# Set-up merged into the dense stage, and slot writes and reads written out with direct index columns

## The chip, the cores and the metric

The kernel runs on one core of one Trainium2 chip. The metric is the device time of one execution in microseconds (us), as the median of several runs. The engines are TensorE (PE), VectorE (DVE), ScalarE (ACT), GpSimd (POOL) and SyncE (SP), each with an instruction stream of its own; they meet through semaphores. Transfers run on 16 DMA engines, and are issued by SP, ACT or POOL.

## The reference

Two graph networks run one after the other on 50000 nodes of 128 features, with 25000 edges sorted by destination:

```python
h = relu(layernorm(x))
h1 = relu(h @ sw1 + segment_sum((h @ w1[type])[src], dst) + h) + b1
x = x + h1 @ sw2 + segment_sum((h1 @ w2[type])[src], dst) + b2
h = relu(layernorm(x))
x = x + gnn2(h)   # three layers: segment_sum(h[src] + edge, dst) @ W, bias, degree scaling
```

## The kernel before

Most nodes have no incoming edge, so the work is split. The program has seven stages, one after the other, each a block with an all-engine barrier at its end.

**`setup`** loads the index arrays by rows (98 partitions, SP, L237 to L241) and the weights (ACT, L259 to L267). DVE turns the indices into floats, compares neighbours and makes the masks; PE transposes four arrays into columns of 128 edges (L367); DVE copies them out as `dst_col`, `end_idx`, `ends_idx`, `odd_col`. POOL builds constants and writes the identity table `row_of_node` (L292). PE, DVE and SP also make and store the in-degree of each edge's node (`count_f`).

**`dense_and_slots`** does two things at once. The *dense loop* is a pipeline over 98 groups of 512 nodes: SP loads a group of `x` (L460), DVE takes the statistics, ACT normalises, PE transposes and multiplies by `sw1` and `sw2`, and SP stores four tables per group (L472); 7 turns of 14 groups, the first two written out and the others in a loop. Beside it, *POOL* first writes for each edge tile the row numbers of its slots into `row_of_node` (196 "puts", L643, 128 four-byte writes each), waits until all have landed, and then reads the rows back by source node (196 "gets", L659). Both go by groups of seven: POOL first copies the seven index columns to a small buffer `id_now` (L638, L655), and for puts the rows to `row_now` (L639); after a group of gets it copies the seven results into `state_idx` (L650). The copies stand there because the loop's counter picks the columns. At the end DVE makes `slot_idx` (L534 to L538).

**`relational`** runs twice (gathers, type matrices, sums by destination), and **`conv`** three times; `conv` of layer 3 gathers with `state_idx` columns directly from code that is written out (L1096).

Semaphore waits that the prediction speaks of: a group of puts waits for the landing of the group two before it (`slots_put[h]`), and the first get for that of all puts.

Of the kernel before, what the change touches and what calls it, by code (L numbers as in the profile page):

```python
# [24 lines left out]
P = 128  # L25
# [67 lines left out]
class Program:  # L93
# [25 lines left out]
    def build(self):  # L119
        nc = self.nc  # L120
        with ExitStack() as ctx:
# [19 lines left out]
            self.slot_row = sb("slot_row", [P, TILES], I32)  # L141
# [7 lines left out]
            self.setup()  # L149
# [15 lines left out]
    def setup(self):  # L165


        nc, ins = self.nc, self.ins
        with ExitStack() as ctx:
            def sb(name, shape, dt=F32):  # L170
                return ctx.enter_context(nc.sbuf_tensor(name, shape, dt))

            sems = []

            def sem(name):
                sems.append(nc.alloc_semaphore(name))
                return sems[-1]

            dst_r = sb("dst_r", [HALF, 2, P], I32)
            next_r = sb("next_r", [HALF, 2, P], I32)  # L180
            src_r = sb("src_r", [HALF, 2, P], I32)
            typ_r = sb("typ_r", [HALF, 2, P], I32)
            half_i = sb("half_i", [HALF, 2, P], I32)
            odd_i = sb("odd_i", [HALF, 2, P], I32)
            dst_rf = sb("dst_rf", [HALF, 2, P])
            next_rf = sb("next_rf", [HALF, 2, P])
            end_rf = sb("end_rf", [HALF, 2, P])
            inner = sb("inner", [HALF, 2, P])
            src_rf = sb("src_rf", [HALF, 2, P])
            prev_r = sb("prev_r", [HALF, 2, P], I32)  # L190
            prev_rf = sb("prev_rf", [HALF, 2, P])
            joins_r = sb("joins_r", [HALF, 2, P], U8)
            pair_r = sb("pair_r", [HALF, 2, R // 2, P], U8)
            odd_rf = sb("odd_rf", [HALF, 2, P])

            dst_q = sb("dst_q", [P, TILES], I32)
            prev_q = sb("prev_q", [P, TILES], I32)
            dst_qf = sb("dst_qf", [P, TILES])
            prev_qf = sb("prev_qf", [P, TILES])
            same_q = sb("same_q", [P, TILES])  # L200
            ones_q = sb("ones_q", [P, TILES])
            count_q = sb("count_q", [P, TILES])
            firsts = sb("firsts", [P, P])
            later = sb("later", [P, P])
            reach = sb("reach", [P, P])
            carried = sb("carried", [P, P])
            carry = sb("carry", [P, 1])
            in_first = sb("in_first", [P, TILES])
            count_all = sb("count_all", [P, TILES])
            joined = sb("joined", [P, TILES])  # L210
            node_ids = sb("node_ids", [P, NP // P], I32)
            cols_ps = [ctx.enter_context(nc.psum_tensor(f"cols_ps{i}", [P, 512], F32)) for i in range(6)]

            dst_loaded, edges_loaded, weights_loaded = sem("dst_loaded"), sem("edges_loaded"), sem("weights_loaded")
            ident_set, ready_rows, cols_done = sem("ident_set"), sem("ready_rows"), sem("cols_done")
            dve = sem("setup_dve")
            firsts_set, firsts_done, reach_set, carry_done = (
                sem("firsts_set"), sem("firsts_done"), sem("reach_set"), sem("carry_done"))
            rows_stored, count_set, count_stored, ids_set, ids_stored, later_set, ones_set, flip_set = (
                sem("rows_stored"), sem("count_set"), sem("count_stored"), sem("ids_set"), sem("ids_stored"),  # L220
                sem("later_set"), sem("ones_set"), sem("flip_set"))
            ctx.callback(self.free, sems)
            block = ctx.enter_context(nc.Block())

            def rows(a):
                return a.rearrange("(i q f) -> q i f", i=2, q=HALF)

            def bc(a):
                return a.rearrange("(a c) -> a c", a=1).broadcast_to([P, P])

            dst_line = ins["dst_line"]

            @block.sync
            def _(sp):
                for to, of, loaded in ((dst_r, ins["dst"], dst_loaded), (next_r, ins["dst_next"], dst_loaded),
                                       (src_r, ins["src"], edges_loaded), (typ_r, ins["typ"], edges_loaded)):
                    sp.dma_start(to[:, :, :], rows(of)).then_inc(loaded, 16)  # L237
                sp.dma_start(dst_q[:, :], dst_line[1:EP + 1].rearrange("(p j) -> p j", p=P)).then_inc(edges_loaded, 16)
                sp.dma_start(prev_q[:, :], dst_line[0:EP].rearrange("(p j) -> p j", p=P)).then_inc(edges_loaded, 16)

                sp.dma_start(prev_r[:, :, :], rows(ins["dst_prev"])).then_inc(edges_loaded, 16)  # L241

                sp.wait_ge(ready_rows, 1)
                sp.dma_start(rows(self.dst_f), dst_rf[:, :, :]).then_inc(rows_stored, 16)
                sp.dma_start(rows(self.joins_row), joins_r[:, :, :]).then_inc(rows_stored, 16)
                sp.dma_start(self.pairs.rearrange("(i q) r f -> q i r f", i=2), pair_r[:, :, :, :]).then_inc(rows_stored, 16)
                sp.wait_ge(count_set, 1)
                sp.dma_start(self.count_f.rearrange("(p j) -> p j", p=P), count_all[:, :]).then_inc(count_stored, 16)
                sp.wait_ge(count_stored, 16)
                sp.wait_ge(rows_stored, 3 * 16)  # L250
                sp.wait_ge(weights_loaded, 15 * 16)

            @block.scalar
            def _(act):

                act.wait_ge(dst_loaded, 2 * 16)
                for to, of in ((self.sw1, ins["sw1"]), (self.sw2, ins["sw2"]), (self.gw[0], ins["W0"]),
                               (self.gw[1], ins["W1"]), (self.gw[2], ins["W2"])):
                    act.dma_start(to[:, :], of).then_inc(weights_loaded, 16)  # L259
                act.dma_start(self.w1[:, :, :], ins["w1"].rearrange("r c o -> c r o")).then_inc(weights_loaded, 16)  # L260
                act.dma_start(self.w2[:, :, :], ins["w2"].rearrange("r c o -> c r o")).then_inc(weights_loaded, 16)
                for to, of in ((self.b2, ins["b2"]), (self.gb[0], ins["g0"]),
                               (self.gb[1], ins["g1"]), (self.gb[2], ins["g2"])):
                    act.dma_start(to[:, :], bc(of)).then_inc(weights_loaded, 16)
                act.dma_start(self.b1_col[:, :], ins["b1"].rearrange("(c a) -> c a", a=1)).then_inc(weights_loaded, 16)
                for i in range(3):
                    act.dma_start(self.gb_row[0:1, i, :], ins[f"g{i}"].rearrange("(a c) -> a c", a=1)).then_inc(weights_loaded, 16)  # L267

            @block.gpsimd
            def _(pool):  # L270
                pool.memset(self.ident[:, :], 0.0).then_inc(ident_set, 1)
                pool.memset(self.eps[:, :], EPS)
                pool.memset(self.ones[:, :], 1.0).then_inc(ones_set, 1)
                pool.wait_ge(ident_set, 1)
                pool.affine_select(out=self.ident[:, :], in_=self.ident[:, :], compare_op=ALU.not_equal, fill=1.0,
                                   base=0, pattern=[[-1, P]], channel_multiplier=1).then_inc(ident_set, 1)

                pool.memset(self.flip[:, :], 0.0).then_inc(flip_set, 1)
                pool.wait_ge(flip_set, 1)
                pool.affine_select(out=self.flip[:, :], in_=self.flip[:, :], compare_op=ALU.not_equal, fill=1.0,  # L280
                                   base=1 - P, pattern=[[1, P]], channel_multiplier=1).then_inc(flip_set, 1)

                pool.wait_ge(ones_set, 1)
                pool.affine_select(out=later[:, :], in_=self.ones[:, :], compare_op=ALU.is_gt, fill=0.0,
                                   base=0, pattern=[[1, P]], channel_multiplier=-1).then_inc(later_set, 1)

                pool.iota(self.slot_row[:, :].rearrange("p (g k) -> p g k", k=U), pattern=[[P * U, TILES // U], [1, U]],
                          base=NP, channel_multiplier=U)

                pool.iota(node_ids[:, :], pattern=[[1, NP // P]], base=0, channel_multiplier=NP // P).then_inc(ids_set, 1)  # L290
                pool.wait_ge(ids_set, 1)
# [978 lines left out]
```

## Time and profile before

| | us |
|---|---|
| median of 3 runs | 2773.72 (2771.69 to 2777.95) |
| the profiled execution | 2772.83 |
| its span in the profile | 2771.0 |

| engine | busy us | share of the span |
|---|---|---|
| PE | 1853.7 | 67% |
| DVE | 1717.2 | 62% |
| ACT | 1190.3 | 43% |
| POOL | 2033.7 | 73% |

The profile shows one execution; its own time lies 1.8 us above its span. Busy shares are means over stages with different limits: which engine matters is read from each stage.

### The profile page before, as it was taken

What the parts mean: (1) busy time and instruction counts of PE and PEld (TensorE: products, weight loads), DVE (VectorE), ACT (ScalarE), POOL (GpSimd) and SP (SyncE); (2) the same over time, 40 slices, a digit from 0 to 9 for tenths busy, and PEclk for the clock granted to TensorE, in tenths of its full rate; (3) what the DMA queues carried; (4) which work ended last, traced back from release to release, by engine and by line L of the source; (5) the groups of instructions that cost most, each with busy time, mean ns of one, the idle gap of its engine ahead of it and who ended that gap; (6) DMA issues with size and microseconds to landing.
All of it is one profiled execution on the core that took longest, in us unless ns stands there. A gap on an engine that the chain in (4) does not pass through costs nothing. (4 is left out here: it accounts for less than half of the span.)

```text
span 2771.0 us, 48276 instructions
## 1 busy us (share of the span) xinstructions
PE 1853.7 (67%) x9815; PEld 1546.0 (56%) x9815; DVE 1717.2 (62%) x6277; ACT 1190.3 (43%) x3555; POOL 2033.7 (73%) x2086
## 2 busy tenths in 40 slices
PE   5778789208888888799999975565555544434443
PEld 4556677207777777688888865554455532322322
DVE  7778899306666666588888876666566633333332
ACT  5778899301111111477777763343333321101010
POOL 5767677767777777677777757776777767777777
PEclk9999999659999999899999996766666655555555
DMA  8999988313444443344444436666455432222221
GB/s 190 230 254 260 275 288 300 108 29 119 129 132 132 132 126 120 110 144 156 156 144 150 150 128 202 197 202 182 152 158 158 151 96 77 76 80 75 76 81 49
DMA packets 268355, 413.77 MB, mean 149 GB/s; under 512 B 53468, under 2 KB 141186, under 8 KB 268216
## 3 DMA queue, kind: packets, MB, share of 16 engines
q1 hardware_dynamic: 201906, 325.53, 38.2%
q0 software_dynamic: 62784, 85.13, 11.6%
q10 hardware_dynamic: 3526, 1.64, 0.2%
q8 instruction: 41, 0.67, 0.1%
q14 instruction: 98, 0.80, 0.1%
HBM read 249.81 MB, written 180.46 MB: 155 GB/s over the span
## 5 line engine op out<-in xcount | busy, mean ns | idle before, releaser
L1002 PE MATMUL r_y_ps<-w,r_ht_masked 128*128 128x256 f32 x3136 | 753.7, 384 | 0.0
L1211 PE MATMUL c_t_ps<-ident,state 128*128 128x128 f32 x588 | 251.4, 428 | 560.4 <-DMA state<-h_table,slot_idx 435.8
L1002 PEld LDWEIGHTS r_y_ps<-w,r_ht_masked 128*128 128x128 f32 x3136 | 574.4, 193 | 63.5 <-issue 0.2
L1158 DVE TENSOR_TENSOR_SCAN c_agg_t<-joins,c_agg_t,c_t_ps 128x128 f32<-128x128 uint8 x585 | 279.3, 477 | 527.2 <-PE c_t_ps L1213 518.6
L1100 POOL DMA_INDIRECT state<-h_table,slot_idx x392 | 421.2, 1074 | 139.7 <-issue 95.7
L1211 PEld LDWEIGHTS c_t_ps<-ident,state 128*128 128x128 f32 x588 | 113.1, 192 | 650.0 <-DMA state<-h_table,slot_idx 515.6
L1191 ACT ACTIVATE c_shift<-gb,isd_col 128x128 f32<-128x128 f32 x588 | 179.9, 386 | 447.3 <-DVE c_res L1166 438.3
L1220 PE MATMUL c_p_ps<-gw,c_agg_t 128*128 128x128 f32 x1176 | 342.6, 391 | 3.4 <-DVE c_out_h L1176 3.2
L946 ACT ACTIVATE r_odd<-r_y_ps,odd_col 128x128 f32<-128x128 f32 x392 | 143.7, 367 | 422.3 <-PE r_y_ps L1002 419.8
L1220 PEld LDWEIGHTS c_p_ps<-gw,c_agg_t 128*128 128x128 f32 x1176 | 292.2, 305 | 8.7 <-DVE c_agg_t L1158 4.9
L842 DVE SCALAR_TENSOR_TENSOR r_msg<-r_a_ps,join_col,r_msg 128x128 f32<-128x128 f32 x390 | 136.7, 350 | 252.4 <-PE r_a_ps L995 249.7
L1096 POOL DMA_INDIRECT state<-h_table,state_idx x196 | 212.1, 1082 | 81.1 <-issue 42.7
L1106 POOL DMA_INDIRECT result<-c_out_h,end_idx x196 | 213.9, 1091 | 59.9 <-issue 48.3
L643 POOL DMA_INDIRECT row_of_node<-row_now,id_now x196 | 195.8, 999 | 81.9 <-issue 57.6
L659 POOL DMA_INDIRECT row_got<-row_of_node,id_now x196 | 197.5, 1007 | 75.2 <-issue 53.9
L774 POOL DMA_INDIRECT r_src_h<-p_table,r_idx_now x196 | 197.5, 1008 | 73.9 <-issue 46.3
L776 POOL DMA_INDIRECT r_dst_row<-in_x,r_idx_now x196 | 195.0, 995 | 59.7 <-issue 52.1
L774 POOL DMA_INDIRECT r_src_h<-h_table,r_idx_now x196 | 187.3, 956 | 68.5 <-issue 54.9
L776 POOL DMA_INDIRECT r_dst_row<-p_table,r_idx_now x196 | 187.2, 955 | 59.8 <-issue 44.5
L1213 PE MATMUL c_t_ps<-ident,c_edge 128*128 128x128 f32 x588 | 230.9, 393 | 0.0
L1176 DVE SCALAR_TENSOR_TENSOR c_out_h<-c_p_ps,isd_col,c_res 128x128 f32<-128x128 f32 x588 | 193.2, 330 | 0.2
L1011 PE MATMUL r_t_ps<-ident,r_src_h 128*128 128x128 f32 x392 | 114.2, 292 | 106.9 <-DMA r_src_h<-h_table,r_idx_now 60.4
(131 smaller groups left out, 3972.1 us busy)
## 6 DMA issues: line engine op xcount, KB each, us to landing
h_table<-h_ring SPq DMA_DIRECT2D x196, 256.0 KB
c_edge<-in_edge SPq DMA_DIRECT2D x84, 448.0 KB, 3.7
x_ring<-in_x SPq DMA_DIRECT2D x98, 256.0 KB
p_table<-p_out_ring SPq DMA_DIRECT2D x98, 256.0 KB
result<-res_ring SPq DMA_DIRECT2D x98, 256.0 KB
r_pair_bc<-pairs SPq DMA_DIRECT2D x56, 448.0 KB
c_res<-h_table SPq DMA_DIRECT2D x56, 448.0 KB
h_table<-c_out_h SPq DMA_DIRECT2D x56, 448.0 KB
```

What stands on the lines that cost most here:

```text
L643: pool.indirect_dma_start(self.row_of_node[:, :], bass.IndirectOffsetOnAxis(ap=id_now[:, h, k:k + 1], axis=0), row_now[:, h, k:k + 1], Non ...
L659: pool.indirect_dma_start(row_got[:, h, k:k + 1], None, self.row_of_node[:, :], bass.IndirectOffsetOnAxis(ap=id_now[:, h, k:k + 1], axis=0 ...
L774: pool.indirect_dma_start(src_h[:, j, :], None, src_table[:, :], bass.IndirectOffsetOnAxis(ap=idx_now[:, j, 0:1], axis=0)).then_inc(src_go ...
L776: pool.indirect_dma_start(dst_row[:, j, :], None, dst_table[:, :], bass.IndirectOffsetOnAxis(ap=idx_now[:, j, 1:2], axis=0)).then_inc(dst_ ...
L1002: last = nc.tensor.matmul(y_ps[s][:, 0:2 * P], ht_masked[:, (j - Y) % 7, q, :], w[:, 2 * q:2 * q + 2, :].rearrange("c r o -> c (r o)"), st ...
L1096: pool.indirect_dma_start(state[:, n, :], None, source[:, :], bass.IndirectOffsetOnAxis(ap=idx[:, n:n + 1], axis=0)).then_inc(gathered[n % ...
L1100: pool.indirect_dma_start(state[:, n, :], None, source[:, :], bass.IndirectOffsetOnAxis(ap=idx[:, n:n + 1], axis=0), bounds_check=EP - 1, ...
L1106: pool.indirect_dma_start(self.out[:, :], bass.IndirectOffsetOnAxis(ap=self.end_idx[:, n:n + 1], axis=0), out_h[:, n % RING, :], None, bou ...
L1158: nc.vector.tensor_tensor_scan(along(agg_t[:, s, :], n), along(self.joins[:, n * P:(n + 1) * P], n), along(t_ps[s][:, 0:P], n), agg_t[:, p ...
L1211: nc.tensor.matmul(t_ps[s][:, 0:P], state[:, n, :], self.ident[:, :], start=True, stop=False, is_transpose=True)
L1213: nc.tensor.matmul(t_ps[s][:, 0:P], edge[:, r, :], self.ident[:, :], start=False, stop=True, is_transpose=True).then_inc(t_done, 1)
L1220: nc.tensor.matmul(p_ps[s][:, 0:P], agg_t[:, s, :], w[:, :], start=True, stop=True).then_inc(p_done, 1)
```

## The change

`setup` is gone, and its work stands in `dense_and_slots`. The host lays out `src`, `dst`, the next edge's `dst` and the type by columns, so that PE's transposes fall away. DVE makes `end_idx` ahead of the loop, and the other pieces stand between the first turns of the dense loop (`early`, by step). The degree count comes behind the loop, on DVE and PE. POOL's puts and gets are written out, 196 each, with a column of `end_idx` or of the loaded `src_c` as the index; a ring of 14 semaphores lets put n go when put n - 14 has landed. `slot_idx` is made at the start of `conv` 3.

```diff
@@ pool @@
-                def put(it, h):
-                    g = 2 * it + h
-                    wait_for(pool, slots_put[h], 16 * U * it)
-                    pool.tensor_copy(id_now[:, h, :], self.end_idx[:, bass.ds(g * U, U)])
-                    pool.tensor_copy(row_now[:, h, :], self.slot_row[:, bass.ds(g * U, U)]).then_inc(staged, 1)
...
+                pool.wait_ge(slot_set, 1)
+                pool.wait_ge(end_set, 1)
+                pool.wait_ge(ids_stored, 16)
+                for n in range(TILES):
+                    wait_for(pool, slots_put[n % RING], 16 * (n // RING))
+                    pool.indirect_dma_start(self.row_of_node[:, :], bass.IndirectOffsetOnAxis(ap=self.end_idx[:, n:n + 1], axis=0),
+                                            slot_ids[:, n:n + 1], None, bounds_check=NP - 1, oob_is_err=False).then_inc(slots_put[n % RING], 16)
+                pool.wait_ge(edges_loaded, 2 * 16)
+                for r in range(RING):
+                    pool.wait_ge(slots_put[r], 16 * TURNS)
+                for n in range(TILES):
+                    wait_for(pool, slots_got[n % RING], 16 * (n // RING))
+                    pool.indirect_dma_start(self.state_idx[:, n:n + 1], None, self.row_of_node[:, :],
+                                            bass.IndirectOffsetOnAxis(ap=src_c[:, n:n + 1], axis=0)).then_inc(slots_got[n % RING], 16)
@@ vector @@
+                early = {4: residual_weight, 6: edge_columns, 7: type_rows, 8: pair_rows}
+                v.wait_ge(ends_loaded, 2 * 16)
+                nc.vector.tensor_copy(next_f[:, :], next_c[:, :])
+                link(nc.vector.tensor_copy(self.dst_col[:, :], dst_c[:, :]))
+                link(nc.vector.tensor_tensor(inner[:, :], self.dst_col[:, :], next_f[:, :], ALU.is_equal))
+                nc.vector.scalar_tensor_tensor(out=self.end_idx[:, :], in0=inner[:, :], scalar=SKIP, in1=self.dst_col[:, :],
+                                               op0=ALU.mult, op1=ALU.add).then_inc(end_set, 1)
                 def step(it, j):
+                    if isinstance(it, int) and it == 0 and j in early:
+                        early[j]()
@@ scalar @@
+                early = {3: load_rest, 8: load_weights, 12: store_rows}
```

`load_rest`, `load_weights` and `store_rows` issue 3, 12 and 3 DMAs on ACT's queue; ahead of its loop ACT issues 7 more.

On POOL, one turn of the loop of puts before (names: `id_now`, `row_now` the small buffers; `staged` counts the copies):

```order
L638 ISA [waits slots_put0]
L638 COPY id_now<-end_idx 128x7
L639 REGISTER_ALU
L639 COPY row_now<-slot_row 128x7
L640 REGISTER_ALU
L643 DMA row_of_node<-row_now,id_now 50176x1 [waits staged]
L643 DMA row_of_node<-row_now,id_now 50176x1 x6
```

and the puts now, from the first on:

```order
L595 IOTA slot_ids 128x196
L602 DMA row_of_node<-slot_ids,end_idx 50176x1 [waits ids_stored,end_set,slot_set]
L602 DMA row_of_node<-slot_ids,end_idx 50176x1 x13
L602 DMA row_of_node<-slot_ids,end_idx 50176x1 [waits slots_put0]
L602 DMA row_of_node<-slot_ids,end_idx 50176x1 [waits slots_put1]
```

The copies and the register work between the DMAs are gone; from the 15th put on each waits on a semaphore of its own. The gets have the same form.

On DVE, the start of the program now, ahead of and between the first groups (`stats`, `mv` are the dense loop's; `next_f` to `sw` the moved work):

```order
L362 CAST next_f<-next_c 128x196 [waits ends_loaded]
L363 CAST dst_col<-dst_c 128x196
L364 TENSOR_TENSOR inner<-dst_col,next_f 128x196 [waits dve]
L365 SCALAR_TENSOR_TENSOR end_idx<-inner,dst_col 128x196 [waits dve]
L393 BN_STATS stats<-x_ring 128x6 [waits x_loaded0]
L393 BN_STATS stats<-x_ring 128x6 x3
L404 BN_AGGR mv<-stats 128x2 [waits d_stats]
L404 BN_AGGR mv<-stats 128x2 x3
L393 BN_STATS stats<-x_ring 128x6 [waits x_loaded1]
L393 BN_STATS stats<-x_ring 128x6 x3
```

Before, 33 DVE instructions of `setup` and a barrier stood ahead of the first `BN_STATS`; now four do.

## Rows read from the trace of the kernel before

**Rows 1.** Busy time by stretch: us, each engine, granted PE clock, DMA share, GB/s.

```profile
18.00:60.00 42.00, 29.05 (x197) 24.73 (x198) 31.71 (x186) 31.64 (x82) 30.20 (x39) 1.00 0.95 200
18.00:306.00 288.00, 214.82 (x1392) 174.72 (x1393) 220.41 (x1142) 230.12 (x588) 205.75 (x252) 0.96 1.02 235
316.00:510.00 194.00, 165.65 (x1106) 134.59 (x1106) 180.71 (x896) 182.19 (x475) 140.84 (x163) 0.98 0.84 298
520.00:560.00 40.00, 0.00 (x0) 0.00 (x0) 0.00 (x0) 0.00 (x0) 28.77 (x37) 0.50 0.02 0
```

**Rows 2.** Ends of all engines at line 377, the dense stage's end: duration ns, start us.

```profile
L377 SPq COMPARE_BRANCH  x1: 38/38/38, 517.5 to 517.5; - x1
...
L377 POOLq DRAIN  x1: 7164/7164/7164, 607.5 to 607.5; - x1
```

**Rows 3.** Timeline from 604 us: start, duration, what, idle before it.

```profile
605.60 0.21 POOL L650 COPY state_idx<-row_got 128x7 int32<-128x7 int32 x1
607.48 0.19 POOL L650 COPY state_idx<-row_got 128x7 int32<-128x7 int32 x1 [1.68 <-DMA row_got<-row_of_node,id_now]
...
615.74 0.34 SPq L805 DMA_DIRECT2D r_count_r<-count_f  x1
```

**Rows 4.** POOL's timeline, between two groups of puts.

```profile
66.51 0.97 POOL L643 DMA_INDIRECT row_of_node<-row_now,id_now  x1 [0.30 <-issue]
67.48 0.20 POOL L638 COPY id_now<-end_idx 128x7 int32 x1
67.62 0.20 POOL L639 COPY row_now<-slot_row 128x7 int32 x1
68.63 0.98 POOL L643 DMA_INDIRECT row_of_node<-row_now,id_now  x1 [0.82 <-POOL row_now L639]
```

**Rows 5.** POOL's timeline, between two groups of gets with the other engines idle.

```profile
534.33 0.96 POOL L659 DMA_INDIRECT row_got<-row_of_node,id_now  x1 [0.30 <-issue]
535.59 0.95 POOL L659 DMA_INDIRECT row_got<-row_of_node,id_now  x1 [0.30 <-issue]
...
537.88 0.97 POOL L659 DMA_INDIRECT row_got<-row_of_node,id_now  x1 [0.75 <-POOL id_now L655]
```

**Rows 6.** The timeline of the first 21 us.

```profile
3.49 0.75 POOL L292 DMA_DIRECT2D row_of_node<-node_ids  x1 [0.32 <-POOL node_ids L290]
3.72 0.87 ACTq L259 DMA_DIRECT2D sw<-in_sw  x2
...
11.40 0.43 DVE L325 SCALAR_TENSOR_TENSOR end_rf<-inner,dst_rf 98x256 f32<-98x256 f32 x1
...
18.08 3.20 SPq L460 DMA_DIRECT2D x_ring<-in_x  x7
...
19.32 1.04 POOL L643 DMA_INDIRECT row_of_node<-row_now,id_now  x1 [0.89 <-POOL row_now L639]
...
20.82 0.87 DVE L504 BATCH_NORM_STATS2 stats<-x_ring 128x6 f32<-128x128 f32 x4 [3.54 <-DMA x_ring<-in_x]
```

**Rows 7.** POOL at the end of its setup, line 169, behind its wait for the table.

```profile
L169 POOLq COMPARE_BRANCH  x1: 38/38/38, 6.9 to 6.9; - x1
```

**Rows 8.** Line 1096 of conv 3: ns min/median/max, and idle time before it.

```profile
L1096 POOL DMA_INDIRECT state<-h_table,state_idx x196: 951/955/1882, 1658.3 to 1929.0; - x196
...
  PE c_t_ps L1213: 16.8, 55
```

**Rows 9.** POOL's timeline: a put in the middle, and from puts to gets.

```profile
188.63 0.97 POOL L643 DMA_INDIRECT row_of_node<-row_now,id_now  x1 [7.83 <-issue]
...
315.23 0.19 POOL L655 COPY id_now<-ends_idx 128x7 int32<-128x7 int32 x1 [9.35 <-DMA row_of_node<-row_now,id_now]
316.23 1.02 POOL L659 DMA_INDIRECT row_got<-row_of_node,id_now  x1 [0.81 <-POOL id_now L655]
```

**Rows 10.** Line 659, the gets from 316 to 510 us and those from 512 us.

```profile
L659 POOL DMA_INDIRECT row_got<-row_of_node,id_now x128: 951/957/1523, 316.2 to 509.5; - x128
...
L659 POOL DMA_INDIRECT row_got<-row_of_node,id_now x67: 951/955/980, 512.1 to 604.6; - x67
```

More of the change, by code:

```diff
@@ new lines, in type_rows, with pair_rows @@
+                def type_rows():
+                    v.wait_ge(rows_loaded, 3 * 16)
+                    nc.vector.tensor_copy(dst_rf[:, :, :], dst_r[:, :, :])
+                    nc.vector.tensor_copy(prev_rf[:, :, :], prev_r[:, :, :])
+                    link(nc.vector.tensor_scalar(half_r[:, :, :], typ_r[:, :, :], 1, None, ALU.arith_shift_right))
+                def pair_rows():
+                    for pair in range(R // 2):
+                        nc.vector.tensor_scalar(pair_r[:, :, pair, :], half_r[:, :, :], float(pair), None, ALU.is_equal)
+                    nc.vector.tensor_tensor(joins_r[:, :, :], dst_rf[:, :, :], prev_rf[:, :, :], ALU.is_equal).then_inc(rows_set, 1)
@@ L531, in _ @@
                 turns(v, DTURNS, DRING, step, DRAIN)
-                v.wait_ge(rows_copied, TILES // U)
-                nc.vector.tensor_scalar(is_slot[:, :], self.state_idx[:, :], float(NP), None, ALU.is_ge)
-                nc.vector.tensor_scalar(slot_f[:, :], self.state_idx[:, :], SKIP - float(NP), None, ALU.add).then_inc(pick, 1)
-                v.wait_ge(pick, 1)
-                nc.vector.scalar_tensor_tensor(out=self.slot_idx[:, :], in0=is_slot[:, :], scalar=-SKIP, in1=slot_f[:, :],
-                                               op0=ALU.mult, op1=ALU.add).then_inc(pick, 1)
+                v.wait_ge(line_loaded, 2 * 16)
@@ new lines, in _ @@
+                v.wait_ge(firsts_done, 1)
+                v.wait_ge(later_set, 1)
+                link(nc.vector.scalar_tensor_tensor(out=reach[:, :], in0=t1[0][:, 0:P], scalar=dst_qf[:, TILES - 1:TILES],
+                                                    in1=later[:, :], op0=ALU.is_equal, op1=ALU.mult))
+                nc.vector.tensor_copy(carried[:, :], count_q[:, TILES - 1:TILES].broadcast_to([P, P])).then_inc(reach_set, 1)
+                nc.vector.tensor_scalar(in_first[:, :], dst_qf[:, :], dst_qf[:, 0:1], None, ALU.is_equal)
@@ L541, in _ @@
+                v.wait_ge(carry_done, 1)
+                link(nc.vector.tensor_copy(carry[:, :], p1[0][:, 0:1]))
+                nc.vector.scalar_tensor_tensor(out=count_all[:, :], in0=in_first[:, :], scalar=carry[:, :], in1=count_q[:, :],
+                                               op0=ALU.mult, op1=ALU.add).then_inc(count_set, 1)
             @block.scalar
             def _(act):
+                act.dma_start(self.sw1[:, :], ins["sw1"]).then_inc(dense_loaded, 16)
+                act.dma_start(self.b1_col[:, :], ins["b1"].rearrange("(c a) -> c a", a=1)).then_inc(dense_loaded, 16)
@@ new lines, in _, with load_rest @@
+                act.dma_start(self.sw2[:, :], ins["sw2"]).then_inc(dense_loaded, 16)
+                act.dma_start(self.b2[:, :], bc(ins["b2"])).then_inc(dense_loaded, 16)
+                act.dma_start(self.gb[2][:, :], bc(ins["g2"])).then_inc(dense_loaded, 16)
+                act.dma_start(src_c[:, :], ins["src_cols"]).then_inc(edges_loaded, 16)
+                act.dma_start(typ_c[:, :], ins["typ_cols"]).then_inc(edges_loaded, 16)
+                def load_rest():
+                    for to, of in ((typ_r, ins["typ"]), (dst_r, ins["dst"]), (prev_r, ins["dst_prev"])):
+                        act.dma_start(to[:, :, :], rows(of)).then_inc(rows_loaded, 16)
@@ new lines, in load_weights @@
+                def load_weights():
+                    act.dma_start(self.w1[:, :, :], ins["w1"].rearrange("r c o -> c r o")).then_inc(rest_loaded, 16)
+                    act.dma_start(self.w2[:, :, :], ins["w2"].rearrange("r c o -> c r o")).then_inc(rest_loaded, 16)
+                    for i in range(3):
+                        act.dma_start(self.gw[i][:, :], ins[f"W{i}"]).then_inc(rest_loaded, 16)
+                        act.dma_start(self.gb_row[0:1, i, :], ins[f"g{i}"].rearrange("(a c) -> a c", a=1)).then_inc(rest_loaded, 16)
+                    for i in range(2):
+                        act.dma_start(self.gb[i][:, :], bc(ins[f"g{i}"])).then_inc(rest_loaded, 16)
+                    dst_line = ins["dst_line"]
+                    act.dma_start(dst_q[:, :], dst_line[1:EP + 1].rearrange("(p j) -> p j", p=P)).then_inc(line_loaded, 16)
+                    act.dma_start(prev_q[:, :], dst_line[0:EP].rearrange("(p j) -> p j", p=P)).then_inc(line_loaded, 16)
@@ new lines, in store_rows @@
+                def store_rows():
+                    act.wait_ge(rows_set, 1)
+                    act.dma_start(rows(self.dst_f), dst_rf[:, :, :]).then_inc(rows_stored, 16)
+                    act.dma_start(rows(self.joins_row), joins_r[:, :, :]).then_inc(rows_stored, 16)
+                    act.dma_start(self.pairs.rearrange("(i q) r f -> q i r f", i=2), pair_r[:, :, :, :]).then_inc(rows_stored, 16)
+                early = {3: load_rest, 8: load_weights, 12: store_rows}
+                act.wait_ge(eps_set, 1)
@@ L543, in step @@
                 def step(it, j):
+                    if isinstance(it, int) and it == 0 and j in early:
+                        early[j]()
                     g = at(it, j, H0)
@@ L588, in _ @@
             def _(pe):
+                pe.wait_ge(ident_set, 2)
                 def step(it, j):
+                    if isinstance(it, int) and it == 0 and j == P1:
+                        pe.wait_ge(sw1_set, 1)
+                        pe.wait_ge(dense_loaded, 5 * 16)
                     g = at(it, j, T1)
@@ L646, in keep @@
-                def keep(it, h):
-                    g = 2 * it + h
-                    wait_for(pool, slots_got[h], 16 * U * it + 16 * U)
-                    pool.tensor_copy(self.state_idx[:, bass.ds(g * U, U)], row_got[:, h, :]).then_inc(rows_copied, 1)
-                def get(it, h):
-                    g = 2 * it + h
-                    wait_for(pool, rows_copied, g - 1)
-                    pool.tensor_copy(id_now[:, h, :], self.ends_idx[:, bass.ds(g * U, U), 0]).then_inc(staged, 1)
-                    pool.wait_ge(staged, G + g + 1)
-                    pool.nop(nofuse=True)
-                    for k in range(U):
-                        pool.indirect_dma_start(row_got[:, h, k:k + 1], None, self.row_of_node[:, :],
-                                                bass.IndirectOffsetOnAxis(ap=id_now[:, h, k:k + 1], axis=0)).then_inc(slots_got[h], 16)
@@ L662, in _ @@
-                put(0, 0)
-                put(0, 1)
-                with pool.Fori(1, TURNS) as it:
-                    put(it, 0)
-                    put(it, 1)
-                for h in range(2):
-                    pool.wait_ge(slots_put[h], 16 * U * TURNS)
-                get(0, 0)
-                get(0, 1)
-                with pool.Fori(1, TURNS) as it:
-                    keep(it - 1, 0)
-                    get(it, 0)
-                    keep(it - 1, 1)
-                    get(it, 1)
@@ new lines, in _ @@
+                pool.wait_ge(ones_set, 1)
+                pool.affine_select(out=later[:, :], in_=self.ones[:, :], compare_op=ALU.is_gt, fill=0.0,
+                                   base=0, pattern=[[1, P]], channel_multiplier=-1).then_inc(later_set, 1)
+                pool.iota(slot_ids[:, :].rearrange("p (g k) -> p g k", k=U), pattern=[[P * U, TILES // U], [1, U]],
+                          base=NP, channel_multiplier=U).then_inc(slot_set, 1)
+                pool.wait_ge(slot_set, 1)
+                pool.wait_ge(end_set, 1)
@@ L680, in relational @@
+                for n in range(TILES):
+                    wait_for(pool, slots_got[n % RING], 16 * (n // RING))
+                    pool.indirect_dma_start(self.state_idx[:, n:n + 1], None, self.row_of_node[:, :],
+                                            bass.IndirectOffsetOnAxis(ap=src_c[:, n:n + 1], axis=0)).then_inc(slots_got[n % RING], 16)
+                for r in range(RING):
+                    pool.wait_ge(slots_got[r], 16 * TURNS)
     def relational(self, layer):
@@ L1146, in _ @@
             def _(v):
+                if layer == 3:
+                    nc.vector.tensor_scalar(is_slot[:, :], self.state_idx[:, :], float(NP), None, ALU.is_ge)
+                    nc.vector.tensor_scalar(slot_f[:, :], self.state_idx[:, :], SKIP - float(NP), None, ALU.add).then_inc(pick, 1)
+                    v.wait_ge(pick, 1)
+                    nc.vector.scalar_tensor_tensor(out=self.slot_idx[:, :], in0=is_slot[:, :], scalar=-SKIP, in1=slot_f[:, :],
+                                                   op0=ALU.mult, op1=ALU.add).then_inc(pick, 1)
                 for t in range(TILES + DRAIN):
@@ L1244, in tiled, with columns @@
         return a.reshape((EP,) + a.shape[2:])
+    def columns(a):
+        return tiled(a).reshape(TILES, P).T
     extra = EP - E
```

308 lines of the change are left out of this document (110 added, 198 removed).

## The prediction

> **What bounds the kernel now.** I read the stretches first, because busy shares over the whole span mix seven stages. In the dense stage all engines work until about 510 us; from 520 us on the stretch shows POOL alone, 28.77 us busy in 40 us, and nearly no DMA traffic [rows 1]. The ends of the engines say the same in one place: SP, whose last act is to wait for the dense loop's stores, is through at 517.5 us, and POOL reaches its end at 607.5 us [rows 2]. So the stage's length is POOL's chain of 196 puts and 196 gets, and the dense loop has 90 us to spare. Behind it comes a fixed tail: the last get ends at 605.60, its data is waited for and copied at 607.48, POOL's drain takes 7.16 us, and the next stage's first DMA goes out at 615.74 [rows 2, 3]. Inside the chain most of the time is the DMA instruction itself: a put takes 0.97 us and starts 0.30 after the one before, so one every 1.27 us [rows 4]; a get one every 1.26 us [rows 5]. I take that pitch as POOL's floor, since the 0.30 stands there with nothing to wait for. What is not floor is the seam between two groups of seven: from 66.51 to 68.63, 2.12 us instead of 1.27 [rows 4]; for gets from 535.59 to 537.88, 2.29 instead of 1.26 [rows 5].
>
> **The change part by part.** All terms are against the profiled execution, 2772.83 us, which is 0.9 below the median shown, 2773.72; the result is shifted by that.
>
> *The start.* The first put now stands at 19.32 us [rows 6]. Afterwards it needs three things. The identity table: its DMA starts at 3.49 today and POOL is past its wait at 6.9, so 3.4 us [rows 6, 7]; with the number instruction moved to the front of POOL's program the DMA can start near 1.6, and lands near 5.0. The two index loads: ACT waits today for the same two places in SP's queue and issues at 3.72 [rows 6], so DVE can begin there. `end_idx`: four DVE instructions of at most the 0.43 us of the old one [rows 6] give an estimate of 1.4 us, so 5.1. With the step to POOL's first DMA (0.89 today [rows 6]) I take 6.0 us: **-13.3 us**. Bounds: 5.3 if the step is the usual 0.30; 8.9 if the loads land twice as late beside ACT's seven (7.4, and 1.4 for DVE): -14.0 and -10.4.
>
> *The puts.* 196 in 28 groups have 27 seams, each of which falls from 2.12 to 1.27 us [rows 4]: 27 x 0.85 = **-23.0 us**. That presumes that a DMA with a wait of its own and a strided index column keeps the pitch. Both stand in conv 3, which gathers straight from `state_idx` columns: its DMAs have a median of 0.955 us, and 55 of them stood behind a wait for PE with 16.8 us of idle time in all, 0.305 each [rows 8], the same as without a wait. So the wait costs nothing while it is fulfilled. Other lost time in the puts stays: one stall of 7.83 us ahead of a put [rows 9], and a few long spans. Bounds: -23.0 and nothing (the DMA engines hold the puts at today's average; a rival below).
>
> *From puts to gets.* The wait for the landing, 9.35 us, stays; the copy and its hand-over, 316.23 - 315.23 = 1.0 us [rows 9], becomes 0.30: **-0.7 us**.
>
> *The gets.* 27 seams fall from 2.29 to 1.26 us [rows 5]: 27 x 1.03 = **-27.8 us**. But more gets now run beside the dense loop, and there they are slower. From 316.2 to 509.5 us the 128 gets have a mean pitch of 193.3/127 = 1.52 us; the 67 after 512.1 have 92.5/66 = 1.40, with seams in both [rows 10]. The difference is 0.12 each. With the chain as summed, the gets begin near 279 us; if the dense loop still ends near 510, (510 - 279)/1.38 = 167 of them lie beside it, 39 more: 39 x 0.12 = **+4.7 us**. Bounds: 0 if the dense loop ends earlier, and 39 x (1.523 - 0.957) = 22 us if each of these takes the longest span seen [rows 10]. I take 0.12, because the median beside the dense loop, 0.957, is that of the quiet gets, 0.955 [rows 10]: few are hit.
>
> The Trainium skill, in SBUF — State Buffer, section "SBUF: two separate sides", has a rule that speaks against this: descriptors of a DMA issued by GpSimd are written by its cores, which a VectorE instruction in a 2-port mode locks out. Its next section gives some 620 ns alone and 3100 beside a copy; by that fivefold figure the 39 gets would cost an estimated 39 x 3.8 = 149 us and the change would lose. The trace's longest, 1.523 against 0.955, says that such a lock, if it is one, is short here, and the sum goes by the trace.
>
> *The tail.* Landing and drain stay. `slot_idx`, taken from DVE's end, lay inside POOL's drain, and costs nothing at the start of conv 3, where nobody needs it; 0.
>
> *The dense loop*, off the path, gets heavier: DVE's moved pieces, 25 DMA issues in ACT's stream (18 of them between activations, 0.87 us per two [rows 6], about 8 us), and the degree count behind it. All of `setup` took until 18.08 us and the loop's first load was issued there [rows 6]; it now goes out behind two DMAs. If none of the set-up work overlapped, the loop would end where it does today, at 517.5; with ACT's issues 525. POOL's chain as summed releases the stage at 615.74 - 60.1 = 555.6. So 30 us are left. The waits that are new in the loop's first turns (PE for `sw1` ahead of its first product; DVE for the edge columns; ACT, with its activations queued behind, for the masks that it stores) hold up the loop alone, and lie within the 17 us of set-up that this bound grants them.
>
> **Sum:** -13.3 - 23.0 - 0.7 - 27.8 + 4.7 = -60.1 us. 2772.83 - 60.1 = 2712.7 for the profiled execution, and with the 0.9 added back **2714 us** for the median. The POOL chain: first put 6.0, last put done near 270, first get 279, last get done 545, next stage 556.
>
> **The rivals.**
>
> 1. *The DMA engines hold the puts.* Over 18 to 306 us the DMA share is 1.02 against 0.84 while gets run [rows 1], so the engines are full while puts run, and a faster issue could end in a longer queue. Then the puts keep today's 286.6 us (19.32 to 305.9): 2714 + 23 = 2737. Against it: the pitch of 1.27 is reached in the midst of that stretch [rows 4]. Chance 0.13.
>
> 2. *The dense loop ends last.* The Trainium skill, in DMA: Bandwidth & Descriptors, section "SWDGE vs HWDGE vs iDMA", says that each DMA engine takes turns between the queues that software and hardware descriptors feed; so full engines would slow the loop, not the puts. In rows: if the loop ran through 263 us of puts at the 200 GB/s of its slowest stretch, it would move 52.6 MB instead of 288 x 235 = 67.7, and needs 15.1/0.298 = 51 us more at the 298 GB/s beside the gets, less the 25 us by which the puts are shorter [rows 1]: +26, so 525 + 26 = 551, still within 556. It has to end another 5 us later to show at all; at 20 us later it gives 2714 + 15 = 2729. Chance 0.06.
>
> 3. *Gets beside the dense loop are all long* (the bound above): 2714 + 17 = 2731. Chance 0.04.
>
> 4. *The change does not do what it says on POOL*: the seam's 0.85 us reappears spread over the DMAs, as waits. Only the start and the crossing remain: 2773.7 - 14 = 2760. Rows 8 speak against it. Chance 0.03.
>
> 5. *Slower: the ring of 14.* A put may go when put n - 14 has landed, so the pitch is at least landing/14. Today's last landing took 9.35 us [rows 9], and 14 x 1.27 = 17.8 us are covered. With the engines full, landings could grow as more puts are under way. The point from which it decides: the mean put takes 263.6/196 = 1.345 us in my sum, and 60 us over 196 puts make it 1.65, a landing of 23 us. At 27 us the pitch is 1.93 and the time 2714 + 196 x 0.58 = 2828. Nothing in the trace shows a landing over 10 us. Chance 0.04.
>
> **How the numbers follow.** My case, 2700 to 2724 us by the start's bounds, the stall and a longer or shorter dense loop, has 0.66; a time below 2700, if stalls of POOL fall away too, 0.04. The range 2698 to 2737 holds my case with its better end and rivals 1 to 3, beyond which less than 0.2 lies. About 0.2% (5.5 us) is what a measurement can tell here from no change; only rivals 4 and 5 come near or past it. Faster 0.94, same 0.02, slower 0.04.
>
> **What would show it.** Right: the first put at 5 to 9 us; puts and gets at 1.25 to 1.30 us with no seam, the stall excepted; the wait from puts to gets 8 to 12 us; POOL last into the barrier with a drain of about 7 us, SP at its end well before; later stages unchanged in length, moved by 60 us. Wrong: waits of POOL on the landing of a put (rivals 1, 5), SP past POOL at the stage's end (2), a mean get span well over 1.06 us (3), a pitch over 1.35 in quiet stretches (4).

## Result and the profile after

The changed kernel takes **2695.83 us** (median of 4 runs, 2692.16 to 2700.21) against 2773.63 on the same chip: ratio **0.9718**, interval 0.9704 to 0.9731. Faster, as forecast, but 2.2 us below the low end of the range. Its profiled execution spans 2692.1 us; a second profile of each kernel (before 2778.8, changed 2689.7) shows what is the kernel's and what is one run's. That second run of the kernel before was the slowest of its eight (2780.46, median 2771.29), so the last column holds some of the spread between runs. "Next stage" is POOL's first gather there.

| part, us | forecast | first pair | second pair |
|---|---|---|---|
| first put | -13.3 | 19.32 to 7.25: -12.1 | -11.7 |
| puts | -23.0 | 286.6 to 256.8: -29.8 | -34.0 |
| last put to first get | -0.7 | 10.35 to 7.85: -2.5 | -0.4 |
| gets | -27.8 + 4.7 | 289.4 to 260.2: -29.2 | -29.1 |
| last get to next stage | 0 | 11.17 to 12.52: +1.35 | +1.4 |
| later stages | 0 | 2154.2 to 2147.5: -6.7 | 2160.0 to 2144.8: -15.2 |
| sum | -60.1 | -78.9 | -89.1 |

The stretches of the changed kernel, to be read beside [rows 1] (us, engines' busy time, clock, DMA share, GB/s):

```profile
18.00:60.00 42.00, 29.21 (x196) 25.86 (x197) 27.03 (x146) 26.63 (x69) 32.24 (x33) 0.88 1.02 209
18.00:264.00 246.00, 184.40 (x1165) 151.84 (x1166) 180.44 (x925) 186.82 (x477) 188.97 (x188) 0.93 1.06 233
272.00:505.00 233.00, 200.23 (x1335) 162.54 (x1334) 216.10 (x1079) 218.88 (x570) 179.94 (x175) 0.98 0.83 292
```

While puts ran, the DMA share was 1.06 (1.02 before), so the engines were as full as before, and the puts took 30 us less. The engines' ends, which answer to [rows 2]:

```profile
L166 SPq COMPARE_BRANCH  x1: 38/38/38, 511.8 to 511.8; - x1
...
L166 POOLq DRAIN  x1: 7916/7916/7916, 534.2 to 534.2; - x1
```

SP was through 22 us before POOL: the chain of puts and gets still sets the stage's end. The start ([rows 6]) in the timeline:

```profile
1.70 0.73 POOL L580 DMA_DIRECT2D row_of_node<-node_ids  x1 [0.32 <-POOL node_ids L578]
...
4.54 0.36 DVE L365 SCALAR_TENSOR_TENSOR end_idx<-inner,dst_col 128x196 int32<-128x196 f32 x1
...
7.25 1.04 POOL L602 DMA_INDIRECT row_of_node<-slot_ids,end_idx  x1 [2.87 <-DMA row_of_node<-node_ids]
```

`end_idx` is done at 4.90, as summed (5.1). The table's DMA goes out at 1.70 (3.49 before), but POOL waits for its landing until 7.25. POOL's puts at the place of the old seam ([rows 4]), then two gets ([rows 5]) and the crossing ([rows 9]):

```profile
62.52 0.97 POOL L602 DMA_INDIRECT row_of_node<-slot_ids,end_idx  x1 [0.30 <-issue]
63.80 1.21 POOL L602 DMA_INDIRECT row_of_node<-slot_ids,end_idx  x1 [0.30 <-issue]
65.31 0.97 POOL L602 DMA_INDIRECT row_of_node<-slot_ids,end_idx  x1 [0.30 <-issue]
...
271.86 1.00 POOL L609 DMA_INDIRECT state_idx<-row_of_node,src_c  x1 [7.85 <-DMA row_of_node<-slot_ids,end_idx]
...
527.37 0.95 POOL L609 DMA_INDIRECT state_idx<-row_of_node,src_c  x1 [0.30 <-DMA state_idx<-row_of_node,src_c]
528.62 0.94 POOL L609 DMA_INDIRECT state_idx<-row_of_node,src_c  x1 [0.30 <-DMA state_idx<-row_of_node,src_c]
```

No seam is left. The whole group of puts, and what stood before them (us, times):

```profile
L602 POOL DMA_INDIRECT row_of_node<-slot_ids,end_idx x196: 968/974/1532, 7.3 to 263.0; - x196
...
  issue: 47.0, 154
  DMA row_of_node<-slot_ids,end_idx: 12.5, 41
```

41 puts are put down to a landing, at 12.5/41 = 0.30 us each, which is the step without a wait (47.0/154 = 0.31): the ring of 14 never held one up.

### The profile page after: what moved, and what is told of

The parts are those of the page before. It is cut to its first block and busy times, and to the rows that moved or that the text cites. A ratio compares the mean times of both kernels' runs of the same rounds, so it can differ in the third digit from the quotient of the medians.

```text
span 2692.1 us, 47834 instructions
## 1 busy us (share of the span) xinstructions
PE 1858.4 (69%) x9807; PEld 1552.6 (58%) x9807; DVE 1714.3 (64%) x6274; ACT 1190.5 (44%) x3555; POOL 2008.7 (75%) x1974
## 3 DMA queue, kind: packets, MB, share of 16 engines
q0 software_dynamic: 62784, 85.13, 12.2%
## 5 line engine op out<-in xcount | busy, mean ns | idle before, releaser
L609 POOL DMA_INDIRECT state_idx<-row_of_node,src_c x196 | 200.7, 1024 | 67.3 <-issue 57.9
L602 POOL DMA_INDIRECT row_of_node<-slot_ids,end_idx x196 | 197.3, 1007 | 62.3 <-issue 47.0
```

Source lines behind the costliest of these rows:

```text
L602: pool.indirect_dma_start(self.row_of_node[:, :], bass.IndirectOffsetOnAxis(ap=self.end_idx[:, n:n + 1], axis=0), slot_ids[:, n:n + 1], No ...
L609: pool.indirect_dma_start(self.state_idx[:, n:n + 1], None, self.row_of_node[:, :], bass.IndirectOffsetOnAxis(ap=src_c[:, n:n + 1], axis=0 ...
```

## Experiments

Sixteen runs; the ratios are against the kernel before, on the same chip. First the parts apart.

**Direct puts and gets alone**, on the old set-up.

```diff
-pool.indirect_dma_start(..., IndirectOffsetOnAxis(ap=id_now[:, h, k:k + 1], axis=0), ...)
+pool.indirect_dma_start(..., IndirectOffsetOnAxis(ap=self.end_idx[:, n:n + 1], axis=0), ...)
```

> The kernel before with its set-up stage as it was; only the puts and gets are written out with direct index columns and the ring of 14. My theory (the seams cost more than the quiet ones that were priced: 29 us in the puts with the stall, 2.5 at the crossing, 29 in the gets): first put at 19 us as before, puts about 257 us, crossing about 8, gets about 260, next stage near 556, time 2773.6 - 60 = 2713 us, or 2707 if the shorter later stages belong to this part. Rival 1 (the stall of 7.83 us was an event of one run and the parts help each other): 2720. Rival 2 (the gain in puts and gets needs the quieter columns and buffers of the merged stage): 2735 or more.

2702.86 us, 0.975 (0.9735 to 0.9765). Puts 259.5, gets 257.7, and no gap behind put 113: my theory, with the later stages in it (2145.6 us), and 4 us less than the 2707 given for that case.

**The merged set-up alone**: the changed kernel with the old form of POOL's part.

```diff
-                for n in range(TILES):
-                    wait_for(pool, slots_put[n % RING], 16 * (n // RING))
...
+                put(0, 0)
+                put(0, 1)
+                with pool.Fori(1, TURNS) as it:
+                    put(it, 0)
+                    put(it, 1)
```

> The changed kernel, but with the puts and gets looped and staged through the small buffers as before: the merged set-up alone. My theory: first put near 7.3 us, puts and gets at today's 287 and 289 us, next stage near 604, time 2773.6 - 12 = 2761 us; the later stages are unchanged. Rival (the later stages' 7 us belong to the merged set-up, by layout or memory addresses): POOL's gathers of the later stages at a median of 947 ns instead of 955, time 2754. Rival (the dense loop, heavier now, stretches the copies): 2766 to 2773.

2759.37 us, 0.9953 (0.9938 to 0.9968). First put 8.04, puts 287.8, gets 288.2, and a time near the theory's 2761; but POOL's gathers of the next stage have a median of 945 ns and the later stages take 2146.4 us, as the first rival said.

**Only the puts, only the gets** written out, on the kernel before: each half of the first diff by itself.

> The kernel before with its set-up, its gets looped and copied as before; only the puts are written out with direct columns and a ring of 14. Puts 257 to 261 us instead of 287 to 290 (23 for seams, the rest for the stall behind put 113), gets 289 with the gap behind get 113 as before: 2772 - 29 = 2743 us. Rival (a faster row of puts makes the later gets or the crossing slower): 2750 or more. If POOL's gathers of the later stages fall to 945 ns here, that hangs on the puts' part, and the time is 8 us less again, 2735.

> The kernel before with its set-up, its puts looped and copied as before; only the gets are written out with direct columns and a ring of 14. Puts 284 to 290 us with the gap behind put 113, gets near 258 instead of 289 (fewer of them beside the dense loop than in the changed kernel, 12 x 0.09 = 1 us less than its 260): 2772 - 31 = 2741 us. If the gathers of the later stages fall to 945 ns here, that hangs on the gets' part, and the time is 8 us less again, 2733.

Puts alone 2731.39, 0.9854 (0.983 to 0.9877), puts 256.6, later gathers 944 ns. Gets alone 2750.54, 0.9926 (0.99 to 0.9952), gets 258.0, later gathers 958 ns. Each term comes by itself in its own stretch, and the change of the later stages follows the puts. The time of the gets alone missed, by 9.5 us over the 2741 expected: two of its four runs took 2744 to 2745 us and two 2756. The profiled one (2744.33) has the gets 31.4 us shorter than before and the step to the next stage 3.5 longer (14.70); what sets the two longer runs apart is not shown.

**The loops written out, the copies kept.**

```diff
-                with pool.Fori(1, TURNS) as it:
+                for it in range(1, TURNS):
```

> The kernel before; only the two loops of puts and gets are written out, and the copies to the small buffers stay, with the same waits. If the copies and their hand-over are the seams (my theory): a seam of 2.1 us in puts and 2.3 in gets stays, time within 3 us of before, 2771 to 2775, except that the 7.83 us stall goes if it was the loop's: 2764 to 2767. Rival (the loop's register work and branch make the seams): the seams fall to below 1.6 us and the time to 2735 or less.

2765.1 us, 0.9972 (0.9961 to 0.9983); puts 287.6, gets 283.2. The copies are the seams: those of the puts keep a mean of 2.21 us (2.19 before), those of the gets 2.25 (2.40), so the loop's share is small. Writing out alone is worth 8 us (5 to 11 by the interval). The time fell where I had put it if the gap behind put 113 went, but the gap stayed (5.58 us), so it is not the loop's; the gets are 6.2 us shorter instead.

**Second profiles** of both kernels, with no edit.

> The kernel before, for a second profile. If the 7.83 us stall in the puts and POOL's 955 ns a gather in the later stages belong to the kernel, both come again: one put with a gap of 7 us or more, medians of 955 in the later stages, their lengths within 1 us of the first profile. If they belong to one run: no such gap, and medians that differ by some ns. Time 2773.6 within 3 us by either.

> The changed kernel, for a second profile. If its steps are its own and not one run's: first put 7 to 8 us, puts 255 to 260 us with no gap over 2 us, crossing 6 to 10, gets 258 to 262, tail 11 to 12; gathers of the later stages at 947 ns if that belongs to the kernel, up to 957 if to the run. Time 2696 within 4.

Before 2771.29 (0.9999); changed 2691.26, 0.9707 (0.9689 to 0.9724). The second profile of before shows the gap behind the same put (the line below); that of the changed kernel shows no gap over 1.2 us between puts or between gets. The later stages of before took 2160.0 us here and 2154.2 in the first profile, not within the 1 us that I expected.

```profile
190.09 0.97 POOL L643 DMA_INDIRECT row_of_node<-row_now,id_now  x1 [7.33 <-issue]
```

**What the gap hangs on.** The changed kernel with two semaphores a series; the written-out copies with 14; the changed kernel with 14, waited for by groups.

```diff
-            slots_put = [sem(f"slots_put{i}") for i in range(RING)]
+            slots_put = [sem(f"slots_put{i}") for i in range(2)]
...
-                    wait_for(pool, slots_put[n % RING], 16 * (n // RING))
+                    h = n // U % 2
+                    if n % U == 0:
+                        wait_for(pool, slots_put[h], 16 * U * (n // RING))
```

In the copies' kernel each DMA of two groups counts on its own:

```diff
-                                                row_now[:, h, k:k + 1], ...).then_inc(slots_put[h], 16)
+                                                row_now[:, h, k:k + 1], ...).then_inc(slots_put[h * U + k], 16)
```

> The changed kernel with direct index columns, but puts and gets count on two semaphores each, as before, and wait only at the start of each group of seven. If the stall behind put 113 and get 113 (counted within their series; 5 to 7 and 2 us, in all four kernels with copies and in neither without) hangs on the two semaphores, it comes again here: 2696 + 8 = 2704 us. If it hangs on the copies to the small buffers: no gap over 2 us, puts 257 us, gets 260, time 2696 within 4.

> The kernel with the two loops written out and the copies kept (the run before it of that kind: puts 288 us, gets 283, gap of 5.58 us behind put 113), but every put and get of a pair of groups counts on a semaphore of its own, 14 for each series, and a group waits for seven of them. If the stall hangs on the two semaphores it goes: puts near 282 us, gets near 281, time 2765 - 8 = 2757. If it hangs on the copies it stays: a gap of 5 us or more behind put 113, time 2765, or 1 to 5 us more for the waits on six more semaphores a group.

> The changed kernel with its 14 semaphores a series, but POOL waits only at the start of each group of seven, for seven of them, as the kernel with two semaphores did. If the stall behind the 113th hangs on the number of semaphores: no gap over 2 us, time 2693 within 3 of the changed kernel. If it hangs on waiting by groups: gaps of 2 to 7 us behind put 113 and get 113, time 2693 + 4 to 10.

Two semaphores, direct columns: 2702.58, 0.9752 (0.9731 to 0.9773), 11 us above the changed kernel of the same comparison, and in POOL's timeline

```profile
156.12 1.23 POOL L604 DMA_INDIRECT row_of_node<-slot_ids,end_idx  x1 [0.30 <-issue]
164.29 0.97 POOL L604 DMA_INDIRECT row_of_node<-slot_ids,end_idx  x1 [6.94 <-issue]
...
434.92 0.94 POOL L613 DMA_INDIRECT state_idx<-row_of_node,src_c  x1 [3.63 <-issue]
```

the gap is back, behind the 113th put and the 113th get. It follows the count and not the time: in the kernel before the same put stands at 180 us. The puts are 8.5 us longer than in the changed kernel's second profile; the gets are as long as there (260.0 and 260.2) in spite of their gap. Group waits on 14: 2697.71, 0.9727 (0.9711 to 0.9743), no such gap. With direct columns the gap thus hangs on the number of semaphores on which the DMAs count, and waiting by groups does not make it. With copies that is only part of it. Copies with 14: 2763.94, 0.9967 (0.9953 to 0.9981); the gap in the puts is 1.97 instead of 5.58 us, that in the gets 1.91 instead of 2.19, and the time is nearer the 2765 given for a gap that stays than the 2757 for one that goes.

**A ring of 4** in the changed kernel.

```diff
-                    wait_for(pool, slots_put[n % RING], 16 * (n // RING))
+                    wait_for(pool, slots_put[n % 4], 16 * (n // 4))
```

> The changed kernel with a ring of 4 semaphores instead of 14: put n waits for the landing of put n - 4, which gives the length of a landing. If a landing takes the 6.5 to 10 us that POOL waited between puts and gets, less what passes before the issue ends, the pitch is 1.7 to 2.5 us, and the time 2693 + 392 x 0.4 to 1.2 = 2850 to 3160. If a single landing is short (under 5 us) and the crossing's wait is another thing: pitch 1.28, time 2693 within 5.

2870.72, 1.0352 (1.0318 to 1.0386).

```profile
L602 POOL DMA_INDIRECT row_of_node<-slot_ids,end_idx x196: 968/972/1537, 7.5 to 452.3; - x196
...
  DMA row_of_node<-slot_ids,end_idx: 213.0, 105
```

Puts come every 2.28 us on average, and 105 of them waited for a landing. Where such a wait shows, put n starts 9.4 us on average after put n - 4, and at most 12.2: so long does a put take from the start of its row to its landing here, though its row lasts 0.97. The gets keep 1.26, and the trace gives their time to landing (us min/median/max):

```profile
DMA to landing us min/median/max: 2.2/2.3/5.6
```

The Trainium skill, in Perfetto Trace Analysis, section "DMA Instruction — SWDGE (GPSIMD)", says that the row of such a DMA ends when its descriptors are written, not when its data has moved; the trace agrees. The gap behind put 113 is 3.04 us here, with four semaphores, and the only one over 1 us that is not put down to a landing; behind get 113 there is none.

**What shortens the later stages.** Their code is the same, yet POOL's gathers there take 944 to 947 ns in some kernels and 955 to 958 in others. The next stage's line in the changed kernel, and in the second profile of before (ns min/median/max):

```profile
L709 POOL DMA_INDIRECT r_src_h<-h_table,r_idx_now x196: 943/947/1014, 544.6 to 1032.7; - x196
```

```profile
L774 POOL DMA_INDIRECT r_src_h<-h_table,r_idx_now x196: 951/956/1010, 618.8 to 1110.5; - x196
```

The first try took spare semaphores in the dense stage of the kernel before:

```diff
+            spare = [sem(f"spare{i}") for i in range(22)]
```

> The kernel before with 22 more semaphores taken in its dense stage and used by nothing, so that later stages get other semaphores. POOL's gathers of the later stages had a median of 955 ns in three runs of kernels that take few semaphores in the dense stage, 945 to 948 in three that take more or others, and those stages were 5 to 14 us shorter. If that hangs on which semaphores a gather counts on: median 947 here, time 2773 - 7 = 2766. If it varies from kernel to kernel with its code, or from run to run: 955, time 2773 within 3.

2771.86 us, 1.0001 (0.9988 to 1.0014), 955 ns. That edit gave the next stage's gathers no other semaphores: they count on numbers 99 to 112, as in the kernel before. The traces settle the question all the same, since those are the numbers in all eighteen profiles, with short and with long gathers: the numbers are not the cause.

What remained common was what POOL runs first: a copy or an indirect DMA, and in which order its set-up stands. Four kernels, each with one such edit (the added copy and the added gather are used by nothing):

```diff
+                pool.tensor_copy(scrap[:, :], self.slot_row[:, 0:U])
                 for n in range(TILES):
```

> The kernel with the written-out direct puts and gets and the old set-up, with one copy of 128 x 7 (its result is used by nothing) on POOL ahead of the first put. If the length of POOL's later gathers hangs on whether POOL copies before its first indirect DMA: they go back from 945 to 955 ns, the later stages from 2146 to 2156 us, and the time from 2703 to 2713. If it does not: 945 ns, 2703.

> The changed kernel with one copy of 128 x 7 (used by nothing) on POOL ahead of the first put. By the same theory 955 ns and 2703 us instead of 2693; otherwise 944 to 947 ns and 2693. The merged set-up with copies had 945 to 951 ns, which speaks for the second.

```diff
+                pool.iota(node_ids[:, :], ...)
+                pool.wait_ge(ids_set, 1)
+                pool.dma_start(self.row_of_node..., node_ids[:, :])
                 pool.memset(self.ident[:, :], 0.0)
```

> The kernel before, with only the numbers of the nodes and the store of the node table moved ahead of POOL's constants in the set-up, as in the merged set-up. If the order of POOL's first instructions sets the length of its later gathers: 945 ns, later stages 2146 us instead of 2156, time 2762. If not: 955 ns and 2772. The first put stays at 18 to 19 us, since all engines end the set-up together.

```diff
+                pool.indirect_dma_start(scrap[:, :], None, self.row_of_node[:, :],
+                                        bass.IndirectOffsetOnAxis(ap=self.ends_idx[:, 0, 0:1], axis=0)).then_inc(scrap_got, 16)
+                pool.wait_ge(scrap_got, 16)
                 put(0, 0)
```

> The kernel before, with one more gather of 128 rows (used by nothing), waited for, on POOL ahead of its first copy. If a copy ahead of the first indirect DMA makes the later gathers longer: 945 ns, later stages 2146 us; the start is 3 to 6 us later for the gather's landing, time 2767. If not: 955 ns, time 2776.

The next stage's gathers, ns min/median/max, in the first, third and fourth:

```profile
L739 POOL DMA_INDIRECT r_src_h<-h_table,r_idx_now x196: 949/955/1020, 554.6 to 1046.1; - x196
```

```profile
L774 POOL DMA_INDIRECT r_src_h<-h_table,r_idx_now x196: 944/945/1021, 612.5 to 1100.5; - x196
```

```profile
L778 POOL DMA_INDIRECT r_src_h<-h_table,r_idx_now x196: 940/944/1012, 618.1 to 1105.6; - x196
```

Direct with a copy first: 955 ns, 2712.83, 0.9792 (0.976 to 0.9825). Changed with a copy first: 945 ns, 2696.76, 0.9724 (0.9693 to 0.9755). Set-up order alone: 945 ns, 2761.6, 0.9961 (0.9947 to 0.9976). Gather first: 944 ns, 2758.59, 0.9957 (0.994 to 0.9975), though its first put is 4.6 us later; that is 8 us under the 2767 expected, with later stages of 2138.6 us, the shortest of all. That a copy first is enough falls with the second kernel. Amended afterwards by the set-up's order, the rule fits all eighteen profiles: in the old order a copy ahead of the first indirect DMA makes the later gathers 10 ns longer, and with the table's store ahead of the constants it does not. No run was made to test the amended rule, and none separates the order of the instructions from their place in the program. Over all profiles the later stages take 2146.2 us on average in eleven (2138.6 to 2152.9) and 2156.4 in the seven with long gathers (2151.5 to 2160.0): 10 us apart, though the two spreads overlap. What POOL does differently inside the instruction no run shows.

## Why the prediction was right in direction and wrong in size

*Right.* POOL's chain was the bound and still is; the start, the seams and the crossing went as priced, within 2.5 us each. Seams of puts: 27 at a mean of 2.19 us became 1.29, -24.3 (forecast -23.0). Seams of gets: 18 beside the dense loop at 2.46 and 9 after it at 2.28 became 27 at 1.34, -28.6 (forecast -27.8). Waits of their own on 14 semaphores cost nothing between the DMAs.

Of the 18.8 us by which the first pair beats the sum, the two wrong steps make 17.2.

*Wrong, first step: "Other lost time in the puts stays: one stall of 7.83 us".* It went, 7.5 us of it, and with it two smaller ones behind gets 29 and 113, 3.0 us. I took a gap put down to no wait for a fixed loss; the one behind put 113 belongs to counting on two semaphores, which the change replaced with 14, and in a smaller part to the copies, which it removed. Second profiles, the run with two semaphores and the copies with 14 show it. Why the count of semaphores matters stays open.

*Wrong, second step: "later stages unchanged in length".* They became 6.7 us shorter in the first pair and 15.2 in the second, 10 us by the averages above. POOL's gathers there fell from 955 to 947 ns; the runs tie that to what POOL runs first, which the merged set-up and the removed copies both change, and leave the mechanism open.

*Smaller misses.* The first put waited for the table until 5.5 us after the DMA's start instead of 3.4, which cost 1.2 of the start. (The start's upper bound of 8.9 leaves out POOL's own step; 7.25 lies inside it either way.) With the dense loop's end put at 505 us, 47 more gets lay beside it, not 39, at 1.339 - 1.250 = 0.09 us each, not 0.12: 4.1 us for the 4.7 forecast, so two errors nearly cancelled. My 0.12 was taken from groups that held the gaps and the longer seams. The tail is 1.35 longer; with the same direct gets it is 11.35 on two semaphores and 11.55 on four, so the 14 make most of it. The crossing varies from 6.6 to 10.8 us over all kernels, so how much of its 2.5 is the change's is not shown.

*The rivals.* DMA engines: full, and no limit (puts 256.8, not 286.6). Dense loop last: SP at 511.8, 5.7 us earlier than before. Gets all long: their rows last 1.02 us on average. Seams spread as waits: the step between DMAs stays 0.30. Ring of 14: a landing of 9.4 us on average and 12.2 at most in the run with four, under the 17.8 that it covers. The longest of the 196 gets took 1.424 us against a median of 0.947. By the fivefold figure that the prediction took from the Trainium skill, SBUF — State Buffer, section "A bandwidth-pool intuition that's wrong (but worth ruling out)", gets beside a VectorE copy would be near 4.7 us long, an estimate. From 275 to 500 us VectorE ran no copy, so that case did not arise here; beside what it did run (0.16 to 0.72 us on average) the 1.424 decides.

The case "below 2700, if stalls of POOL fall away too" was named and given 0.04; its condition is what happened, though the prediction gave no reason why the stalls should go.

## What to carry to other kernels

Where one engine issues hundreds of DMAs, count the time between them, not their busy time: staging copies for seven indices cost 0.9 to 1.1 us per group of seven. A gap with no wait beside it is worth a second profile: if it comes at the same count, it is the program's, and an edit may remove it. Before calling later stages unchanged, compare their commonest instruction to the nanosecond.

## What the hardware showed beyond that

- The 113th of a series of POOL's indirect DMAs is followed by a gap: 5.0 to 7.8 us idle (0.30 elsewhere) in puts that count on two semaphores, 3.0 on four, 2.0 (with copies) or none on 14; 1.8 to 3.6 in gets on two, 1.9 with copies on 14, none with direct columns on four or 14. Why the 113th is open.
- One copy or gather more, or another order, at POOL's start can change all its later gathers by 10 ns in 950, and this kernel by some 10 us; three lines moved in the kernel before are worth 0.4% (0.9947 to 0.9976).
